# A new order of the same pieces on every engine of a delta-rule and feed-forward layer

### Which function is being tuned?

```python
def attn(x):                                    # H = 4 heads of 64
    q = short_conv(x @ Wq.T, conv_q)            # 4 taps, silu; k and v alike
    beta = sigmoid(x @ Wb.T)
    delta_out = delta_rule_chunkwise(q, k, v, beta)   # T = inv(I - A) per chunk, then a scan over chunks
    local_s, local_m, local_l = fir(v, 3 taps), fir(v, 15 taps), fir(v, 63 taps)
    probs = softmax(logits(x) / temp) * (1 - 5 * eps) + eps
    o = probs[0]*local_s + probs[1]*local_m + probs[2]*local_l + probs[3]*delta_out + probs[4]*v
    return rmsnorm(o, norm_w) @ Wo.T

def ffn(x):
    xr = mu_r * x + (1 - mu_r) * x_prev         # x_prev: the token before
    xk = mu_k * x + (1 - mu_k) * x_prev
    return sigmoid(xr @ W_r.T) * (square(relu(xk @ W_k.T)) @ W_v.T)

x = x + layernorm(attn(layernorm(x)))
x = x + layernorm(ffn(layernorm(x)))
```

### What was edited?

Only the lists of calls change, on all five engines; no function is changed, added or taken away, and no index is dropped. Cut to the parts that move most:

```diff
         # SyncE, start of the list
-            rows_of(0, 0); small_load(); rows_of(0, 1); rows_of(1, 0); rows_of(1, 1); wv_load(); weight_load(0); wgate_load(); weight_load(1)
-            weight_load(2); weight_load(3); weight_load(4); consts_load(); weight_load(5); toep_in(0); toep_in(1); toep_in(2); rows_of(2, 0)
+            rows_of(0, 0); rows_of(0, 1); wv_load(); weight_load(0); small_load(); rows_of(1, 0); consts_load(); weight_load(1); weight_load(2)
+            weight_load(3); toep_in(0); wgate_load(); weight_load(4); toep_in(1); rows_of(1, 1); rows_of(2, 0); toep_in(2); rows_of(2, 1); xT_store(0)
...
         # SyncE, chunks 0 and 1
-            gram_store(3); values_in(0); block_in(3); window_in(6); products_in(0); products_in(1); window_in(7); diag_in(2); direct_in(0)
-            gram_store(4); rows_in(0); values_in(1); window_in(8); diag_in(3); gram_store(5); solved_store(0); block_in(4); solved_in(0)
+            gram_store(3); diag_in(2); rows_in(0); block_in(3); diag_in(3); window_in(6); direct_in(0); values_in(0); window_in(7); products_in(0)
+            products_in(1); gram_store(4); values_in(1); solved_store(0); gram_store(5); window_in(8); solved_in(0); gram_store(6); solved_in(1)
...
         # TensorE, filter stage
-            fir_tile(6); fir_tile(7); fir_turn(0); fir_turn(1); fir_tile(8); fir_turn(2); fir_turn(3); fir_tile(9); fir_tile(10); fir_tile(11)
-            fir_turn(4); fir_tile(12); fir_turn(5); fir_turn(6); fir_turn(7); fir_tile(13); fir_tile(14); fir_tile(15); fir_turn(8); fir_tile(16)
-            fir_turn(9); fir_turn(10); fir_turn(11); beta_turn(); fir_tile(17); fir_tile(18); fir_turn(12); fir_tile(19); fir_turn(13); fir_tile(20)
-            fir_turn(14); fir_turn(15); fir_tile(21); fir_tile(22); fir_turn(16); fir_turn(17); fir_tile(23); fir_turn(18); fir_tile(24); fir_turn(19)
-            fir_tile(25); fir_tile(26); fir_turn(20); fir_tile(27); fir_turn(21); fir_tile(28); fir_turn(22); fir_tile(29); fir_tile(30); fir_turn(23)
-            fir_tile(31); fir_turn(24); fir_turn(25); fir_turn(26); fir_turn(27); fir_tile(32); fir_turn(28); fir_tile(33); fir_turn(29); fir_tile(34)
+            fir_tile(7); fir_tile(8); fir_tile(9); fir_tile(10); fir_tile(11); fir_turn(0); fir_turn(1); fir_turn(2); beta_turn(); fir_turn(3)
+            fir_tile(12); fir_turn(4); fir_turn(5); fir_turn(6); fir_turn(7); fir_tile(13); fir_tile(14); fir_turn(8); fir_turn(9); fir_turn(10)
+            fir_turn(11); fir_tile(15); fir_tile(16); fir_tile(17); fir_tile(18); fir_tile(19); fir_tile(20); fir_turn(12); fir_turn(13); fir_turn(14)
+            fir_turn(15); fir_tile(21); fir_tile(22); fir_tile(23); fir_turn(16); fir_turn(17); fir_turn(18); fir_turn(19); fir_tile(24); fir_tile(25)
+            fir_tile(26); fir_tile(27); fir_turn(20); fir_turn(21); fir_turn(22); fir_turn(23); fir_tile(28); fir_tile(29); fir_tile(30); fir_tile(31)
+            fir_turn(24); fir_turn(25); fir_turn(26); fir_turn(27); fir_tile(32); fir_tile(33); fir_turn(28); fir_turn(29); fir_tile(34); fir_tile(35)
...
         # TensorE, chunk stage, an example
-            proj(9, 1, 0); scan_so(1); low_first(2); gram(8, 1); low_second(2); x_turn(0); proj(9, 1, 1); off_first(2); off_second(2); ffn_r(0)
-            low_first(3); o_turn(1); ffn_k(0); low_second(3); y_rows(1); off_first(3); sumsq(9, 1); k_turn(2); proj(10, 0, 1); proj(10, 0, 0)
+            proj(9, 1, 0); scan_so(1); low_first(2); x_turn(0); proj(9, 1, 1); low_second(2); gram(8, 1); off_first(2); off_second(2); ffn_k(0)
+            ffn_r(0); o_turn(1); low_first(3); k_turn(2); low_second(3); y_rows(1); sumsq(9, 1); off_first(3); proj(10, 0, 1); proj(10, 0, 0)
```

More of the change, by code:

```diff
@@ L468, in _ @@
[L468 to L475, removed]
@@ new lines, in _ @@
+            direct_in(5); block_in(11); solved_in(7); diag_in(10); diag_in(11); direct_in(6); window_in(14); rows_in(5); values_in(6); rows_out(2)
+            products_in(8); window_in(15); values_in(7); gram_store(12); solved_store(2); block_in(12); rows_in(6); direct_in(7); solved_in(8)
+            rows_out(3); diag_in(12); products_in(9); gram_store(13); block_in(13); direct_in(8); rows_in(7); diag_in(13); solved_in(9); rows_out(4)
+            values_in(8); solved_in(10); gram_store(14); direct_in(9); diag_in(14); block_in(14); values_in(9); gram_store(15); rows_in(8)
@@ new lines, in _ @@
+            block_in(15); rows_out(5); products_in(10); diag_in(15); direct_in(10); products_in(11); values_in(10); rows_in(9); solved_in(11)
+            rows_out(6); products_in(12); rows_out(7); values_in(11); direct_in(11); solved_store(3); rows_in(10); products_in(13); solved_in(12)
+            values_in(12); solved_in(13); rows_in(11); direct_in(12); rows_out(8); solved_in(14); products_in(14); values_in(13); direct_in(13)
+            rows_out(9); rows_in(12); products_in(15); values_in(14); solved_in(15); rows_in(13); direct_in(14); rows_out(10); values_in(15)
@@ L655, in _ @@
+            solve_column(0, 0); solve_column(0, 1); solve_column(0, 2); solve_column(0, 3); solve_column(0, 4); solve_column(0, 5); solve_column(0, 6)
             solve_column(0, 7); solve_column(0, 8); solve_column(0, 9); solve_column(0, 10); solve_column(0, 11); solve_column(0, 12)
-            solve_column(0, 13); halo(0); solve_column(0, 14); direct(0); norms(1); pow_o(0); solve_begin(1); pow_y(0); direct(1); solve_column(1, 0)
-            solve_column(1, 1); pow_x(0); norms(2); solve_column(1, 2); solve_column(1, 3); pow_o(1); solve_column(1, 4); solve_column(1, 5)
@@ L658, in _ @@
[L658 to L673, removed]
+            solve_column(0, 13); solve_column(0, 14); halo(0); direct(0); norms(1); pow_o(0); solve_begin(1); solve_column(1, 0); solve_column(1, 1)
@@ new lines, in _ @@
+            pow_y(0); direct(1); pow_x(0); solve_column(1, 2); norms(2); solve_column(1, 3); solve_column(1, 4); pow_o(1); solve_column(1, 5)
+            solve_column(1, 6); solve_column(1, 7); solve_column(1, 8); solve_column(1, 9); solve_column(1, 10); halo(1); solve_column(1, 11)
+            solve_column(1, 12); solve_column(1, 13); solve_column(1, 14); pow_y(1); direct(2); pow_x(1); norms(3); pow_o(2); pow_f(0); output(0)
+            direct(3); pow_y(2); halo(2); pow_x(2); norms(4); pow_o(3); pow_f(1); halo(3); output(1); pow_y(3); direct(4); pow_x(3); norms(5)
@@ new lines, in _ @@
+            pow_o(4); pow_f(2); direct(5); output(2); pow_y(4); halo(4); solve_begin(2); solve_column(2, 0); pow_x(4); solve_column(2, 1)
+            solve_column(2, 2); solve_column(2, 3); solve_column(2, 4); norms(6); solve_column(2, 5); solve_column(2, 6); pow_o(5); solve_column(2, 7)
+            solve_column(2, 8); solve_column(2, 9); solve_column(2, 10); solve_column(2, 11); solve_column(2, 12); pow_f(3); halo(5)
+            solve_column(2, 13); solve_column(2, 14); output(3); pow_y(5); direct(6); pow_x(5); norms(7); pow_o(6); pow_f(4); direct(7); halo(6)
@@ new lines, in _ @@
+            output(4); pow_y(6); pow_x(6); norms(8); pow_o(7); halo(7); pow_f(5); direct(8); output(5); pow_y(7); pow_x(7); norms(9); direct(9)
+            pow_o(8); pow_f(6); solve_begin(3); solve_column(3, 0); solve_column(3, 1); solve_column(3, 2); output(6); solve_column(3, 3); pow_y(8)
+            solve_column(3, 4); halo(8); solve_column(3, 5); pow_x(8); norms(10); solve_column(3, 6); solve_column(3, 7); pow_o(9); pow_f(7)
+            solve_column(3, 8); solve_column(3, 9); output(7); solve_column(3, 10); direct(10); solve_column(3, 11); pow_y(9); solve_column(3, 12)
@@ new lines, in _ @@
+            halo(9); solve_column(3, 13); solve_column(3, 14); pow_x(9); pow_o(10); norms(11); pow_f(8); halo(10); output(8); pow_y(10); direct(11)
+            pow_x(10); pow_o(11); norms(12); direct(12); pow_f(9); halo(11); pow_y(11); output(9); pow_x(11); pow_o(12); norms(13); direct(13)
+            pow_f(10); output(10); halo(12); pow_y(12); pow_x(12); pow_o(13); norms(14); pow_f(11); output(11); pow_y(13); direct(14); halo(13)
+            pow_x(13); norms(15); pow_o(14); pow_f(12); output(12); pow_y(14); direct(15); pow_x(14); halo(14); pow_o_half(0); pow_o_half(1)
@@ new lines, in _ @@
+            off_out(2); values(2); k_relu(0); state_out(1); silu(9, 3); x_means(1); silu(9, 1); r_tanh(0); low_out(3); silu(9, 2); oT_out(1)
+            gram_out(8, 1); ktok_out(2); square(9, 3); square(9, 2); silu(9, 0); y_squares(1); off_out(3); tap(10, 1); x_squares(1); tap(10, 0)
+            u_out(2); silu(10, 0); silu(10, 1); state_out(2); k_square(0); xf_out(1); gram_out(9, 0); o_square(2); tap(10, 2); values(3); tap(10, 3)
+            low_out(4); f_squares(0); r_tanh(1); gram_out(9, 1); k_relu(1); silu(10, 2); oT_out(2); k_square(1); silu(10, 3); x_means(2)
@@ new lines, in _ @@
+            square(13, 2); square(13, 3); y_squares(5); u_out(6); tap(14, 0); tap(14, 1); x_squares(5); low_out(7); xf_out(5); state_out(6)
```

(88 more changed lines are left out.)

247 lines of the change are left out of this document (90 added, 157 removed).

### What did one profiled run look like?

One profiled execution on the slowest core, in us unless ns is written; L12 is line 12 of the kernel. 1 busy time (PEld: TensorE's weight loads), 2 busy tenths in 40 slices (PEclk: granted clock), 3 DMA queues, 4 the chain that ended last, 5 costly groups with the idle time before them and its releaser, 6 DMA issues.

```text
span 553.4 us, 23792 instructions
## 1 busy us (share of the span) xinstructions
PE 493.1 (89%) x9588; PEld 393.6 (71%) x9588; DVE 386.7 (70%) x1001; ACT 338.0 (61%) x965; POOL 330.3 (60%) x411
## 2 busy tenths in 40 slices
PE   0799969999999889789899999999979899999974
PEld 0677747667777667677787878887757778878763
DVE  4599994558678874773768788779663567666564
ACT  4499993114443664364666776585763577587762
POOL 6788404873335880485665379755567876756853
PEclk9999988999999999997999999999997899999998
DMA  8984445999443463454544453543443144343011
GB/s 278 233 262 135 153 154 138 227 221 190 86 72 78 79 144 49 87 91 73 121 83 89 90 109 67 128 72 61 84 102 58 32 119 98 83 95 80 23 39 38
DMA packets 155740, 61.11 MB, mean 110 GB/s; under 512 B 125040, under 2 KB 147440, under 8 KB 155632
## 3 DMA queue, kind: packets, MB, share of 16 engines
q1 hardware_dynamic: 155632, 59.61, 48.4%
HBM read 40.62 MB, written 18.95 MB: 108 GB/s over the span
## 4 chain that ended last, share of the span: by engine, by line
PE 34%; issue 18%; SPq 15%; POOL 15%; DVE 10%; DMA 3%; ACT 3%; POOLq 0%; DVEq 0%; ACTq 0%
PE bank L1497 9%; PE bank L1558 6%; POOL arena L543 3%; PE bank L1701 3%; PE bank L1442 2%; SPq L436 2%; SPq L386 2%; PE bank L1594 2%; DVE cva L1045 2%; PE bank L1506 2%; SPq L419 2%; PE bank L1738 2%; POOL arena L605 2%; SPq L398 1%; PE bank L1454 1%
## 5 line engine op out<-in xcount | busy, mean ns | idle before, releaser
L1125 DVE SCALAR_TENSOR_TENSOR arena<-bank,small,arena 128x256 f32<-128x256 f32 x192 | 91.2, 481 | 11.8 <-ACT arena L765 7.1
L516 POOL TENSOR_TENSOR seq<-seq 128x256 f32<-128x256 f32 x32 | 23.3, 728 | 64.0 <-DVE seq L1106 56.8
L1106 DVE TENSOR_TENSOR seq<-bank,seq 128x384 f32<-128x384 f32 x64 | 34.7, 555 | 25.9 <-PE bank L1497 21.9
L1497 PE MATMUL bank<-arena 128*64 128x192 f32 x512 | 50.8, 334 | 0.1
L765 ACT ACTIVATE arena<-bank,small 128x256 f32<-128x256 f32 x64 | 29.7, 471 | 29.2 <-PE bank L1558 29.0
L543 POOL TENSOR_TENSOR arena<-seq,powers 128x16 f32<-128x16 f32 x16 | 46.5, 2908 | 0.1
L1497 PEld LDWEIGHTS bank<-arena 128*64 128x64 f32 x512 | 33.3, 136 | 10.3 <-issue 4.1
L1558 PE MATMUL bank<-arena,w_k 128*128 128x268 f32 x128 | 37.0, 419 | 3.8 <-DMA arena<-xnT_scratch 2.5
L625 POOL TENSOR_TENSOR arena<-arena,neg_half 128x8 f32<-128x8 f32 x15 | 25.1, 1671 | 23.0 <-DVE arena L1213 22.9
L1558 PE MATMUL bank<-arena,w_q 128*128 128x268 f32 x128 | 35.8, 403 | 0.0
L1738 PE MATMUL bank<-seq,w_fk 128*128 128x256 f32 x120 | 32.1, 414 | 1.2 <-DVE seq L1265 1.0
(11 more groups left out here) (231 smaller groups left out, 1432.7 us busy)
## 6 DMA issues: line engine op xcount, KB each, us to landing
arena<-v_scratch SPq DMA_DIRECT2D x64, 128.0 KB, 3.2
arena<-fl SPq DMA_DIRECT2D x32, 192.0 KB, 4.8
arena<-fms SPq DMA_DIRECT2D x32, 192.0 KB, 5.9
arena<-xnT_scratch SPq DMA_DIRECT2D x32, 134.0 KB, 2.9
gram_scratch<-arena SPq DMA_DIRECT2D x32, 128.0 KB, 2.5
arena<-x SPq DMA_DIRECT2D x32, 128.0 KB
out<-arena SPq DMA_DIRECT2D x30, 128.0 KB
xnT_scratch<-seq SPq DMA_DIRECT2D x2, 1027.0 KB, 8.3
```

Source lines behind the costliest of these rows:

```text
L1106: nc.vector.tensor_tensor(fprod[:, q % (2 * FPAIRS), :], bank[fir_bank(q)][:, 0:2 * ROW], fgate[:, q // (TILES // 2), :], ALU.mult).then_i ...
L1125: nc.vector.scalar_tensor_tensor(cv[:, t], ps[:, :, j:j + C], conv_w[:, 1 - t // 2, t % 2, j:j + 1], cv[:, t], ALU.mult, ALU.add).then_inc ...
L1497: last = mm(out_[HH[i], 1 - hh], vwin[:, P * pr + 64 * hh + d, :], toep[:, g % NB, :, :, cin, :], start=True, stop=True)
```

### What were the times without the change?

| what | value |
|---|---|
| median of 3 runs | 556.52 us |
| lowest to highest | 555.11 to 561.5 us |
| time of the profiled execution | 555.37 us |
| its span in the profile | 553.4 us |
| TensorE matmul busy | 493.1 us (89%) |
| DVE, ScalarE, GpSimd busy | 386.7, 338.0, 330.3 us |
| mean granted TensorE clock | 0.973 |

### Faster or slower?

Run time went down by 4.0%.

The changed kernel takes 534.69 us (median of 4 runs, 532.79 to 536.25), the kernel before 555.82 us beside it (555.08 to 561.5). The ratio is 0.960, with a 95% interval of 0.952 to 0.967: 21 us faster, where 5 were forecast. The profiled executions have spans of 553.4 and 530.7 us, 22.7 apart.

A forecast was written before the change was run, and what follows sets the result against it. The prediction took TensorE to bound most of the kernel. Its terms, 2 + 1.8 + 1.5, gave some 5.3 us off 556.5, or 551.2; it predicted 551.0 us, range 545.0 to 557.5.

The forecast's parts named there:

- The start: Start and stage A: constants issued seventh, not behind twelve others; TensorE starts 2.5 to 3 us sooner, 2 us let through.
- The filter stage: Filter tiles: interruptions fall from about 40 to 26; 14 x 0.15 is 2.1 us off TensorE, less 0.3 for late sums.
- Behind the filter stage: After the filter tiles: gram, scan, solve and feed-forward pieces move a few places; 1 to 2 us off, least certain.
- The strongest way to the other side: Solve groups: a late transfer or solve column stalls each of four by 2 us; 8 us lost, ending at about 559.

### Why was the prediction wrong: right in direction, a quarter of the size?

**Measured outcome and main cause.** The forecast was 551.0 us with a range of 545.0 to 557.5; the kernel takes 534.69, 21 us less than the 555.82 before. The main cause is the new order behind the filter stage: with all lists old up to there and new behind it the kernel took 542.25 us against 559.99, 17.7 less, and with the reverse 550.68 against 559.29, 8.6 less. The two parts add up to 26.3 us, near the whole 21 us with its interval of 18 to 27. The size was missed because the forecast gave all that lies behind the filter stage 1.5 us. In kind, TensorE loses less: between the profiled executions, 22.7 us apart, its idle time fell by 8.7 us and its busy time for the same matmuls by 14.0.

**The start: right mechanism, a little less.** TensorE was to begin 2.5 to 3 us sooner with the constants loaded earlier, and 2 us to come through. It began 2.3 us sooner (13.51 for 15.78 us), and 1.4 were left at the first filter tile. The forecast took the normalisation of the tokens as fixed at 12.01 us; it began at 12.63, as a small load that DVE's first operation waits for was moved three places back.

**The filter stage: right mechanism, wrong price.** The forecast put a change away from the 128*64 array and back at 0.15 us and counted 14 fewer, 1.8 us net. The stage became 4.8 us shorter (87.52 to 82.74). A change away and back costs 0.31: 5.31 us of busy time for 34 fewer single changes at full clock. The 0.15 was half of it. It was read off the turn alone (0.26 us against 0.11 for a second turn). The chain of the kernel before also shows the other half (rows below): eight tile matmuls that follow a turn take 0.80 us, sixteen take 1.45, so the second eight take 0.65, and the tiles pay 0.15 for the way back.

```profile
106.20 1.45 PE bank L1497 x16
...
108.02 0.80 PE bank L1497 x8
```

The count was short too, 14 where the trace has 17 pairs, as turns among the projections and gram pieces also moved. The Trainium skill, "TensorEngine Tiling (Array Packing)", Key Properties, says that changing the tiling mode drains TensorE. The traces here show such a cost, 0.156 us for each change; whether the array drains, they can't show.

**Behind the filter stage: the step that failed.** The forecast took 1 to 2 us from it and called this its least certain term. It measured 17.7 us with the new order there alone, and as the rest of the whole, 21.1 less the 8.6 of the kernel that is new only up to the filter stage, 12.5 us. The forecast named 7.2 us of idle time from 190 to 240 us and 12.7 at the end, from 480 on, and took 1 to 2 us with no sum behind it. The idle time at the end didn't go: the stretch behind the scan of chunk 9 is 2.4 us longer than before. What went lies between, and the forecast left out three things there:

- Idle time is spread thinly over the chunks, and it adds up. From the last filter tile to the scan of chunk 9 TensorE stood idle for 20.0 us before and 12.4 after, with one single wait over 2 us in each (2.2 and 2.1).
- The price of a change of shape was applied to the filter stage alone. Elsewhere the changes fell by 23, from 239 to 216; at 0.156 us that is 3.6 us. This is an estimate, as the price was measured in the filter stage, and it seems high: with the new order behind the filter stage alone 23 changes fewer left 2.8 us of busy time once the clock is taken out (below).
- The granted clock wasn't counted at all. Before, it stands at 0.97 over the scans of chunks 0 to 8 and at 0.86 between chunks 8 and 9; after, at 0.99 and 1.00.

**What the clock is worth.** Windows of the kernel before, 18 us ahead of a fall and the fall itself; then 18 us of about the same work (around the end of the scan of chunk 8) and the 8 us behind it in the changed kernel:

```profile
396.00:414.10 18.10, 13.42 (x444) 11.29 (x446) 10.51 (x27) 11.29 (x36) 10.47 (x8) 1.00 0.50 102
414.10:420.90 6.80, 5.76 (x135) 4.96 (x127) 2.13 (x7) 1.12 (x2) 4.43 (x11) 0.50 0.32 46
```

```profile
375.00:393.00 18.00, 14.37 (x472) 12.38 (x472) 11.11 (x30) 11.33 (x35) 10.45 (x10) 1.00 0.46 86
393.00:401.00 8.00, 7.71 (x261) 6.57 (x263) 3.93 (x10) 4.88 (x14) 6.26 (x14) 1.00 0.34 49
```

TensorE was busy for 13.42 of 18.1 us, and then ran at 1.2 GHz, half its clock, for 6.8 us; with 14.37 of 18.0 there was no fall. All three kernels with the old lists there on every engine fall at this work (the kernel before at 414.1 us, with the first filter turns regrouped at 416.7, with new lists up to the filter stage at 408.0), the two with the new lists don't. (The kernel that turns back to the old order at the last gram piece falls there too, for 3.4 us at 398.4.) Summed over all stretches at half clock, these lines give TensorE's busy time, before, after, and with the new order behind the filter stage alone:

```profile
sum 30.10, PE 23.95 PEld 19.36 DVE 8.93 ACT 12.14 POOL 14.99; mean PE 3.99 PEld 3.23 DVE 1.49 ACT 2.02 POOL 2.50
sum 18.92, PE 11.08 PEld 8.78 DVE 8.83 ACT 9.51 POOL 7.05; mean PE 2.77 PEld 2.20 DVE 2.21 ACT 2.38 POOL 1.76
sum 20.55, PE 14.59 PEld 11.93 DVE 8.36 ACT 9.30 POOL 0.00; mean PE 4.86 PEld 3.98 DVE 2.79 ACT 3.10 POOL 0.00
```

At full clock the same work would take at least half as long, so the low clock costs at most 12.0 us of busy time before and 5.5 after. That is an estimate of up to 6.4 us of the 14.0 by which busy time fell; the 34 changes of shape fewer in the filter stage account for 5.3, and the 23 elsewhere are left with 2.3 or more. With the new order behind the filter stage alone the span fell by 13.1 us, from 553.4 to 540.3: idle time by 5.6, busy time by 7.5, of which the clock takes up to 4.7 and the 23 changes have the 2.8 that are left. Over single executions the weight of the clock may be higher. The kernel before had a median clock of 0.966 in 20 of them, the changed one 0.983 in four; the share of time lost, (1 - clock) times the time, is 19.3 against 9.1 us at most. Among those 20 the time fell by 4.4 us for each 0.01 of clock (correlation -0.71), though this doesn't part the clock from the idle time that goes with it. As an estimate from these figures, some 5 to 10 of the 21 us run through the clock. That share isn't a separate cause: it came with the new order behind the filter stage (clock 0.981 to 0.990 with it alone, in spite of a fall of 10 us in the one profiled, where the old order gives way to the new, 0.968 to 0.972 without it). The Trainium skill, "TensorE: Matmul & The Clock Gate", What's actually happening, says that a monitor sets the clock by how busy the engine has been; the traces agree in that the lower clock goes with the order that leaves TensorE idle more: 51.6 us idle at a clock of 0.982 in the changed kernel, 60.3 at 0.973 before, and 115.1 and 121.8 at 0.945 and 0.938 in the two kernels with mixed lists.

**The strongest way to the other side: it didn't come.** If late transfers or solve columns stalled the solves, 8 us were to be lost. The four solve groups begin sooner, at 177.4, 220.1, 312.3 and 392.5 us for 183.5, 230.9, 327.6 and 413.2. But the danger is real as soon as lists don't fit: with TensorE's new list and the others' old ones the kernel took 629.38 us, with the reverse 650.7. And with the first filter turns regrouped alone, 2.5 us were won and 2.8 lost again, 2.7 of them in one wait for a load that was issued no sooner.

**What stays open.** The shares of waits, shape changes and clock behind the filter stage are read from traces, not set apart by a run of their own. Idle time and low clock come together in every kernel here, so how much of the gain is the clock's own stays an estimate. Which single moves there end the many small waits wasn't tried.

### What carries over to other kernels?

Price a change of the array shape from both sides, the first piece after it in each direction, and count the changes over the whole list, not only where they are dense. When a bottleneck engine is idle for 8% of a long stage in short waits, here nearly all under 2 us, that share is worth more than any single wait suggests, and idle time that goes can bring granted clock back as well. Lists for several in-order engines are one schedule: fit and exchange them together, and to find where a gain lies cut all lists at the same place, since a better list on one engine alone can be far worse than the old one.

### What did the runs show of the hardware?

One change between weight shapes cost 0.156 us in a saturated stage (5.31 us for 34 changes) and 0.139 us when the turns were regrouped alone (3.06 us for 22). The mean granted clock of one program moved between 0.954 and 0.974 over 20 executions, with times of 553.55 to 566.01 us. About half of that spread (the square of the correlation of -0.71), which looks like noise in a list of times, went with the clock.
